# The high bf16 part of q and k, made by ScalarE instead of VectorE, in a two-layer transformer kernel

**Profiler page.** The page is one execution under the profiler, slowest core; times in us unless marked ns, Lnnn a source line. Parts: engine busy times, 40 slices in busy tenths (PEclk is TensorE's granted clock), DMA queues, the critical chain, the costliest instruction groups (busy, mean ns, idle before and its releaser), DMA issues.

```text
span 953.3 us, 21704 instructions
## 1 busy us (share of the span) xinstructions
PE 811.4 (85%) x7074; PEld 578.4 (61%) x7074; DVE 555.3 (58%) x1631; ACT 458.4 (48%) x926; POOL 450.8 (47%) x646
## 2 busy tenths in 40 slices
PE   3799999999988419888357999999999899999995
PEld 2366666666656218777235666667676577777774
DVE  3778787888896373333247777787766522333321
ACT  2076676777755103333103555556565644444442
POOL 5335454545333216777345556564643444444440
PEclk8599999999998658999657999999999999999998
DMA  3454544444311026777743333333332000000000
GB/s 99 133 149 119 148 117 134 133 130 117 106 39 57 12 102 231 283 281 274 176 112 106 102 95 103 98 94 108 90 113 70 3 1 13 12 11 11 11 11 23
DMA packets 70857, 95.96 MB, mean 101 GB/s; under 512 B 8067, under 2 KB 58531, under 8 KB 66179
## 3 DMA queue, kind: packets, MB, share of 16 engines
q1 hardware_dynamic: 68291, 89.95, 31.0%
q0 software_dynamic: 2496, 5.12, 2.0%
HBM read 51.74 MB, written 19.33 MB: 75 GB/s over the span
## 4 chain that ended last, share of the span: by engine, by line
PE 54%; DMA 11%; DVE 11%; POOL 11%; issue 8%; SPq 3%; ACT 2%; POOLq 0%; DVEq 0%; ACTq 0%
PE banks L1768 8%; PE banks L1593 8%; PE banks L1759 8%; PE banks L1558 8%; PE banks L1578 7%; DMA q_stack<-qk_dram 5%; DVE nmax L1163 3%; DMA q_stack<-mT 3%; POOL routed_y L850 3%; PE banks L1535 3%; POOL work L843 3%; PE banks L1575 3%; PE banks L1555 2%; PE banks L1603 2%; SPq L642 1%
## 5 line engine op out<-in xcount | busy, mean ns | idle before, releaser
L1163 DVE TENSOR_REDUCE nmax<-banks 128x2 f32<-128x512 f32 (+1 forms) x448 | 298.6, 685 | 110.2 <-PE banks L1558 106.5
L969 ACT ACTIVATE stage<-banks 128x512 f32<-128x512 f32 x448 | 260.0, 598 | 140.5 <-PE banks L1578 136.9
L1558 PE MATMUL banks<-k_stack,q_stack 72*128 72x256 bf16 (+1 forms) x1024 | 181.0, 271 | 16.4 <-DMA q_stack<-qk_dram 8.5
L1578 PE MATMUL banks<-q_stack,k_stack 75*128 75x256 bf16 (+1 forms) x1024 | 172.8, 262 | 4.3 <-DMA q_stack<-mT 2.3
L1558 PEld LDWEIGHTS banks<-k_stack,q_stack 72*128 72x128 bf16 x1024 | 91.3, 101 | 56.8 <-DVE nmax L1163 26.6
L1593 PE MATMUL banks<-stage,v 128*32 128x256 f32 (+1 forms) x2048 | 124.3, 360 | 1.4 <-ACT stage L969 1.4
L1768 PEld LDWEIGHTS banks<-late 128*128 128x128 f32 x768 | 98.9, 192 | 38.2 <-issue 38.2
L1578 PEld LDWEIGHTS banks<-q_stack,k_stack 75*128 75x128 bf16 x1024 | 89.5, 98 | 49.7 <-issue 24.1
L777 POOL TENSOR_TENSOR work<-work 128x512 f32<-128x512 f32 x32 | 37.0, 1157 | 157.6 <-DVE work L1155 157.6
L1062 ACT ACTIVATE late<-banks,late 128x512 f32<-128x512 f32 x96 | 66.0, 688 | 82.7 <-PE banks L1759 82.7
L1768 PE MATMUL banks<-late 128*128 128x128 f32 x768 | 99.8, 275 | 0.0
(11 more groups left out here) (199 smaller groups left out, 1256.9 us busy)
## 6 DMA issues: line engine op xcount, KB each, us to landing
late<-late SPq DMA_DIRECT2D x39, 578.0 KB, 3.5
k_stack<-qk_dram SPq DMA_DIRECT2D x96, 192.0 KB
q_stack<-qk_dram SPq DMA_DIRECT2D x96, 192.0 KB
qk_dram<-work SPq DMA_DIRECT2D x64, 192.0 KB, 2.3
late<-L_ffn_W SPq DMA_DIRECT2D x16, 256.0 KB, 6.0
late<-routed_y SPq DMA_DIRECT2D x8, 256.0 KB, 4.7
out<-x SPq DMA_DIRECT2D x7, 256.0 KB, 2.3
x<-L_attn_x SPq DMA_DIRECT2D x3, 512.0 KB, 8.0
```

What stands on the lines that cost most here:

```text
L969: act.activation(probs[:, m % RING, j:j + heads, q0:SEQ], ps_st[:, a.bank(b, u, T_BANKS), 0:heads * (SEQ - q0)].rearrange("p (h q) -> p h ...
L1163: dve.tensor_reduce(nmax[:, b.pair, qt, h:h + heads], ps_s[:, a.bank(b, u, S_BANKS), :].rearrange("p (h k) -> p h k", h=heads), AX.X, ALU.max,
L1558: last = pe.matmul(bank[:, h, :], q_stack[0:STACK, b.ring, h0 + h, qt * P:(qt + 1) * P], k_stack[0:STACK, b.ring, h0 + h, 0:keys], start=n ...
L1578: last = pe.matmul(bank[:, h, :], k_stack[0:SHIFT + PARTS, b.ring, h0 + h, kt * P:(kt + 1) * P], q_stack[0:SHIFT + PARTS, b.ring, h0 + h, ...
```

**Starting point.**

- median of 3 runs: 954.4 us (953.95 to 959.42)
- the profiled execution: 955.02 us, span 953.3 us
- mean granted clock of TensorE in it: 0.927
- TensorE matmuls busy: 811.4 us, 85%
- VectorE busy: 555.3 us, 58%
- ScalarE busy: 458.4 us, 48%
- GpSimd busy: 450.8 us, 47%

**Task.**

```python
x = x + _layernorm(_L0_attn_ref(_layernorm(x), W_qkv, W_o, b_o))      # 16 heads of width 8
x = x + _layernorm(_L0_ffn_ref(_layernorm(x), ...))                   # 8 experts, top 1
x = x + _layernorm(_L1_attn_ref(_layernorm(x), W, b))                 # 16 heads, causal
x = x + _layernorm(_L1_ffn_ref(_layernorm(x), ...))                   # 2 experts and a shared one

def _L0_attn_ref(x, W_qkv, W_o, b_o):
    q, k, v = split(x @ W_qkv)
    scores = einsum('bhqd,bhkd->bhqk', q, k) * SCALE
    out = einsum('bhqk,bhkd->bhqd', softmax(scores), v)
    return out.reshape(B, L, D) @ W_o + b_o
```

**Change tried.** The cast `split_hi` leaves VectorE's program and enters ScalarE's, as an activation with the function Copy. It stands in the same slot (the one behind the eviction of q and k), behind that slot's exponential. Its waits and the semaphore that it raises are the same.

```diff
@@ scalar engine
+                def split_hi(b):
+                    act.wait_ge(sig.qk_sb, 2 * (b.n + 1))
+                    after(act, sig.k_bounced, 16 * (b.n - 1))
+                    after(act, sig.q_bounced, 16 * (b.n - 1))
+                    act.activation(qk_parts[:, b.pair, :, 0, :], qk[:, b.pair], ACT.Copy).then_inc(sig.split_hi, 1)
...
                         if slot == a.at["qk"] and project:
                             qk_out(project)
+                        if slot == a.at["qk"] + 1 and project:
+                            split_hi(project)
@@ vector engine
-                def split_hi(b):
-                    q = b.pair
-                    dve.wait_ge(sig.qk_sb, 2 * (b.n + 1))
-                    after(dve, sig.k_bounced, 16 * (b.n - 1))
-                    after(dve, sig.q_bounced, 16 * (b.n - 1))
-                    dve.tensor_copy(qk_parts[:, q, :, 0, :], qk[:, q]).then_inc(sig.split_hi, 1)
...
-                        if slot == a.at["qk"] + 1 and project:
-                            split_hi(project)
```

**Outcome.** Change in run time: -0.63%.

The changed kernel takes 950.89 us (median of 20 runs), the kernel before 956.56 us (20 runs, the first three of them those of the table above). The ratio is 0.9937, with a 95% interval from 0.9917 to 0.9957: 0.63% faster, about 6 us, with 4 to 8 us inside the interval. Single runs of one kernel lie 10 to 15 us apart (951.90 to 966.63 us before), so what follows is read mostly from the periods of single iterations. Where TensorE's granted clock stays at 1.00 and TensorE doesn't wait longer than usual for a DMA, these repeat within about 0.1 us.

A forecast was written before the change was run, and what follows sets the result against it. TensorE was taken to set the first attention's iterations, VectorE's backlog to delay TensorE in the second's iterations with a routed result. 954.4 - 2.0 + 0.5 gave about 952.9 us, range 949.5 to 956.0 us.

The forecast's parts named there:

- The place: Second attention's five full iterations with a routed result gain, 2.0 us in all; first layer about nothing, other iterations perhaps nothing.
- The term that was mis-sized: Second attention, iterations with a routed result: 0.42 us off VectorE's backlog shortens TensorE's first wait; 5 x 0.4 = 2.0 us.
- GpSimd would start sooner: First attention: GpSimd's subtraction starts some 0.4 us sooner, but feeds a transfer for a later batch; gain there about nothing.
- VectorE's backlog: Second attention, iterations with a routed result: backlog begins with the cast; TensorE waits 0.70 and 0.76 us for row maxima.
- The cost in the pipelines' filling: Filling of both pipelines: nothing hides ScalarE's 0.60 against 0.42 us; 0.2 us each for two to four batches, 0.5 us back.
- The rival: ScalarE's exponentials are tighter: TensorE delayed 0.4 us in each of 26 full iterations, 964.8 us; slower by over 1%: chance 0.04.
- The sum: Whole kernel: 954.4 - 2.0 + 0.5, about 952.9 us.

**Why the prediction was right in sign and place, and too small by a factor of four.**

**The place was right.** The prediction put the gain into the five full iterations of the second attention that also normalise a routed result, and no gain into the plain iterations of the first. With ScalarE's cast in iterations with a routed result alone the kernel took 951.86 us against 957.67 us (ratio 0.9958); with ScalarE's cast everywhere else, 955.23 us against 956.75 us (ratio 0.9985, its interval holds 1). The first layer's period stayed at 15.91 us. The changed kernel's 950.89 us lies in the stated range of 949.5 to 956.0 us.

**The term that was mis-sized.** The prediction took 0.42 us, the length of VectorE's cast, for what such an iteration gains, 2.0 us in five. Measured are 0.84 to 0.88 us each, 4.3 us in five (periods of 16.54 against 15.67 us). The main cause is that VectorE reaches the row maximum for which TensorE waits 0.87 us sooner (4.13 against 3.26 us behind the start of slot 2's row maximum). Two parts make up that 0.87 us:

- 0.33 us is the place of the cast in VectorE's order of time. It is less than its length of 0.42 us, as neighbouring instructions overlap.
- 0.53 us is a hold that the prediction didn't see. VectorE's addition of `gate_eps`, two inputs in SBUF, is held until GpSimd's subtraction ends. It took 0.81 us before and 0.28 us after, and 0.16 us with no GpSimd operation beside it. The Trainium skill, "SBUF — State Buffer", section "Who interferes with whom", says that a VectorE instruction with two SBUF inputs contends with a GpSimd instruction that reads SBUF. By that, the trace agrees: 0.81 us beside the subtraction, its end within 0.02 us of the subtraction's end.

The hold got shorter because the move releases GpSimd sooner. On VectorE the cast stood behind four batch-norm statistics (0.86 us) and a row maximum (0.68 us); on ScalarE only an exponential stands in front of it. So GpSimd's subtraction, which waits for the cast, starts 0.87 us earlier in the iteration, although ScalarE's cast is longer (0.64 against 0.42 us). The prediction saw that GpSimd would start sooner, some 0.4 us in the first layer, but put its worth at nothing, as it only feeds a transfer for a later batch. It also let VectorE's backlog begin with the cast, where VectorE is busy without a gap from 662.98 us on, 2 us ahead of the cast.

GpSimd's later steps come 0.87 us sooner too. That is needed: in the kernel before TensorE came only 0.36 us after GpSimd's last part of the maxima. It is an estimate from this slack that a VectorE that was faster alone would have met this wait after 0.36 us.

Three runs bear this out. With the cast still on VectorE but in front of the row maximum, GpSimd started 0.60 us sooner and the addition took 0.22 us. VectorE's work was the same, and yet the five periods were 2.5 us shorter together (952.14 against 957.67 us for the kernel, ratio 0.996). With the cast on ScalarE and 0.48 us of other work given to VectorE, four of the five periods gained little (16.3 against 16.5 us in three, 16.90 against 16.75 us in one). There VectorE's next operation was held, 0.55 instead of 0.16 us, by GpSimd's next cast, so that the row maximum came only 0.18 us sooner. In the fifth it wasn't held, and the period fell from 16.32 to 15.57 us. With the moments of the routed block, the addition among them, moved in front of the cast, the addition wasn't held (0.16 us), but GpSimd started 0.84 us later. TensorE then waited 1.11 us for the maxima's parts, and the five periods were 1.7 us longer together. The kernel was 1.1% slower (967.65 against 956.75 us), a part of it in stretches ahead of everything that was moved.

**The cost in the pipelines' filling.** 0.5 us was set down for it. In the first filling step the parts of q and k left for DRAM at 15.55 instead of 15.35 us, the 0.2 us that was named for a step; in the next they left at the same time (27.54 and 27.57 us). The filling of the second layer can't be read: its start moved by more than that for reasons that lie ahead of it.

**The last batch.** Its iteration is 0.7 us shorter, as TensorE's wait for the stacked q went from 1.33 to 0.65 us. This isn't a gain of the change as far as the runs show. The loads of q start at the same place of the iteration in both kernels (3.36 and 3.37 us behind the eviction of mT). With the last cast left on VectorE the wait was 0.78 us in one kernel, with it on ScalarE 1.13 us in another.

**The rival.** That the longer cast delays ScalarE's exponentials and with them TensorE, for 964.8 us, didn't happen. ScalarE's gap in the first layer went from 1.20 to 0.96 us and stayed open.

**The sum.** The periods of the five iterations give 4.3 us, where the medians differ by 5.7 us and the interval spans 4 to 8 us. The 1.4 us between them are within the uncertainty and aren't assigned to anything. That the time fell so near the predicted 952.9 us is in part luck with the start: the three runs that the sum began from have a median of 954.4 us, the twenty of the comparison 956.56 us. Of the change itself, 1.5 us were forecast and 5.7 us measured.

**What is still open.** The run that was to take away the hold alone, with the addition as four small operations, didn't tell (956.97 against 957.67 us), because the four cost 0.62 us and an idle 0.16 us by themselves. So no run takes away the hold and leaves all else, and the split into 0.33 and 0.53 us is read from the timelines.

**What to carry to other kernels.**

When an operation moves to another engine, price two things: its length on the old engine, and when its reader is released, which includes all that stood in front of it in the old queue. Here a longer cast (0.64 for 0.42 us) released its reader 0.87 us sooner; putting the cast ahead of one row maximum on the same engine released it 0.60 us sooner and won 2.5 of the 4.3 us without any move. A small operation with a long row (0.81 us for 128x4 elements) is to be compared with the shortest row of its own line (0.16 us), since time in which it is held counts as busy and no wait names it.

**What the runs showed of the hardware.**

VectorE was held by GpSimd until the end of a whole GpSimd instruction, in two forms. Its tensor-tensor addition of 128x4 elements took 0.16 us with no GpSimd work beside it, and from 0.22 to 0.93 us by how much of GpSimd's subtraction was left when it came; twice it ended with another GpSimd instruction (0.49 us beside a multiplication of 128x256, 0.60 us beside the cast). Its tensor-scalar product of 128x4 elements took 0.55 us instead of 0.16 beside a GpSimd cast, and 0.27 us beside the end of a subtraction. Batch-norm statistics of VectorE were not held beside the same subtraction (0.48 us beside it, 0.47 us elsewhere), and neither were four tensor-scalar operations of a single column, which took 0.62 us together beside it and 0.58 us elsewhere. ScalarE's cast of 128x512 from SBUF to SBUF took 0.64 us, where its copy of as many elements out of PSUM took 0.60 us. TensorE waited 1.1 and then 0.55 us in each of three iterations of one kernel. Behind two of them the granted clock of a stretch of 3 us was 0.70 and 0.56, between TensorE's two levels of 1.2 and 2.4 GHz, and behind the third it stayed at 1.00.
